# Loading the edge lists between the rounds of a node update instead of ahead of it, in a graph kernel on one core

## The chip, the cores and the metric

The kernel runs on one core of one Trainium2 chip. The metric is the device time of one execution in microseconds (us). Before the change the median of three runs is 7790.41 us (7787.62 to 7794.19).

## The reference, cut to what matters

12,500 nodes with 128 features, 212,500 edges sorted by destination. Two graph layers, each followed by a residual and a layer norm:

```python
# layer 0
h = silu(edge_rbf @ W1 + b1);  weights = h @ W2 + b2
aggregated = segment_sum(node_feats[col] * weights, row)
combined = concat([node_feats @ Wself + bself, aggregated])
x = layernorm(x + combined @ Wcat + bcat)
# layer 1
a_in  = seg_mean((x @ W_in.T  + b_in)[src],  dst)
a_out = seg_mean((x @ W_out.T + b_out)[dst], src)
x = layernorm(x + gru_cell(concat([a_in, a_out]), x))
```

## The kernel before, in words

The kernel is written by hand, engine by engine: each engine has its own list of instructions, and the order between engines is set only by semaphores that the instructions wait on. SP (SyncE) does nothing but issue transfers, in program order; a wait on SP therefore holds up every transfer that stands behind it.

The work goes through five stages, one after the other:

1. Tables and weights are prepared.
2. For all edges in 208 groups of 1024, the message of each edge is computed and scattered into the DRAM table `msgs`. Beside the 128 message values, each row of `msgs` carries two numbers of its edge, at columns 128 and 129.
3. The sums of layer 0 (`sums0`, V0 = 928 windows of 256 rows of `msgs`, 32 windows an iteration). SP and ACT load the windows (`row_loads`, L463 and L808), PE sums them with a one-hot matmul (L1679), and DVE adds the result into `acc_a` (L1234), counting up `add0_done`.
4. The node update (`update`): for 98 blocks of 128 nodes, in ITU = 7 rounds of two halves of SB = 7 blocks. SP loads a half with two transfers into one of the two halves of `ustage` (L493: old node features; L494: sums of layer 0), PE transposes the two 128x128 tiles of a block (L1698) and multiplies (L1706, L1707, L1708), ACT copies the transposed tiles (L831), DVE adds the residual (L1303, counting up `u_added`) and does the layer norm (L1249 to L1278), and POOL stores each finished half to the DRAM table `x1d` (L664). PE, ACT and DVE run their rounds as a loop.
5. The sums of layer 1: POOL gathers one row of `x1d` for each edge, 128 edges an instruction (L680, 3328 of them over two passes), PE and DVE sum them. After that come the GRU and the output.

The gathers need the source index of each edge, and the one-hots of their sums need its destination. Both stand in an SBUF ring `edge2` of LISTS = 256 tiles, filled by `list_load` (L475): it issues one transfer of 16 tiles (128 partitions x 16 x 8 bytes, 16 KB, L479), waits on SP until that transfer has landed (L480), and tells the other engines through `lists_in` (L481). `ahead` = LISTS // NT = 16 such loads fill the ring before the first gather; the later ones are issued during stage 5.

SP's order around the change is: the last `row_loads`, then the 16 list loads (L484), then a wait until DVE has made all 928 additions (`add0_done`, L496), then the loads of round 0 (`update_in(0)`), then a loop over rounds 1 to 6, and a wait for all stores of `x1d` (L500). In `update_in` the loads of half c wait until `u_added` says that half c - 2 has been added, since they go into its part of `ustage`; the first two halves wait for nothing.

`ustage` lies in the same memory as the windows and one-hots of stage 3; `edge2` has memory of its own.

Of the kernel before, what the change touches and what calls it, by code (L numbers as in the profile page):

```python
# [73 lines left out]
def need(eng, sem, value):  # L74

    if not isinstance(value, int) or value > 0:
        eng.wait_ge(sem, value)
# [9 lines left out]
def gnn_kernel(nc, x, src, dst, edge_attr, W1, b1, W2, b2, Wself, bself, Wcat, bcat,  # L87
# [22 lines left out]
    with ctx:  # L110
# [219 lines left out]
        IT0, IT1, ITU = V0 // NS, V1 // NT, NB // (2 * SB)  # L330
# [30 lines left out]
        def _(sp):  # L361
# [113 lines left out]
            def list_load(half, b):  # L475

                at = (half * GL + b) * NT % LISTS
                of = (dlist if half else msgs)[b * NT * P:(b + 1) * NT * P, (0 if half else D):(2 if half else D + 2)]
                sp.dma_start(edge2[:, at:at + NT, :], of.rearrange("(t p) c -> p t c", p=P)).then_inc(s["list_in"], 16)  # L479
                sp.wait_ge(s["list_in"], 16 * (half * GL + b + 1))  # L480
                sp.sem_inc(s["lists_in"], 1)  # L481

            ahead = LISTS // NT
            for b in range(ahead):  # L484
                list_load(0, b)

            sum_rows = acc_a[:, 0:NB * D].rearrange("p (n d) -> p n d", d=D)

            def update_in(it):
                for h in range(2):  # L490
                    c = 2 * it + h
                    need(sp, s["u_added"], (c - 1) * SB)
                    sp.dma_start(ustage[:, h, 0], xwin[bass.ds(c * (SB * P), SB * P), :].rearrange("(n p) d -> p n d", p=P)).then_inc(x_staged[h], 16)  # L493
                    sp.dma_start(ustage[:, h, 1], sum_rows[:, bass.ds(c * SB, SB), :]).then_inc(x_staged[h], 16)  # L494

            sp.wait_ge(s["add0_done"], V0)  # L496
            update_in(0)
            with sp.Fori(1, ITU) as it:
                update_in(it)
            sp.wait_ge(s["x1_out"], 16 * (NB // SB))  # L500

            sp.dma_start(iota_p, countd.rearrange("(o v) -> o v", o=1).to_broadcast([P, V1])).then_inc(s["count_in"], 16)
# [1297 lines left out]
```

## Time and profile before

| what | value |
| --- | --- |
| median of three runs | 7790.41 us |
| the profiled execution's own time | 7779.21 us |
| its span | 7777.6 us |
| mean granted TensorE clock | 0.693 |
| busy: PE, DVE, POOL | 4794.3, 4105.5, 4972.8 us |
| stage 3 ends (last addition of layer 0) | 2946.23 us into the span |
| stage 4, first matmul to first gather | 2976.58 to 3215.32 us |
| gathers (stage 5) | 3215.32 to 7417 us |

The span is the time from the first to the last instruction in the profile; the profiled execution's own time is 1.6 us longer, and 11.2 us under the median of the timed runs. Times of rows are us from the span's start. "SPq" in a row is SP issuing a transfer, not the transfer itself.

### The profile page before, as it was taken

Reading aid. Unit: us, or ns where it says so; the run is one execution under the profiler, and the core shown is the slowest. Engines: PE = TensorE matmul, PEld = TensorE weight load, DVE = VectorE, ACT = ScalarE, POOL = GpSimd, SP = SyncE. Lnnn points to the kernel's source line nnn. Section 1 sums busy time; section 2 is a strip of 40 time slices with the busy share of each in tenths; the row PEclk is TensorE's granted clock in tenths of the full one; section 3 lists DMA queues with packets and bytes.
Section 4 is the critical chain, followed back from the end, with each engine's and each line's share of the span. In section 5 each row is a group of like instructions: output and inputs, shape, how many; then the busy total and the mean of one; then the engine's idle time right before and its main releaser. Section 6 shows DMA issues by size and latency. Waiting matters only on the chain.

```text
span 7777.6 us, 125749 instructions
## 1 busy us (share of the span) xinstructions
PE 4794.3 (62%) x27084; PEld 4106.4 (53%) x27084; DVE 4105.5 (53%) x16890; ACT 871.4 (11%) x2004; POOL 4972.8 (64%) x5292
## 2 busy tenths in 40 slices
PE   5999999999997887633333533333333333333378
PEld 4777777777777886433333433333333333333344
DVE  6666666666667883543334643345443443333355
ACT  2232222223220001100000000000000000000023
POOL 2777777777772110477777777777777777777710
PEclk7788787778778995566556566556655566555689
DMA  3333333333336773222222222223222222222222
GB/s 103 107 113 111 109 113 109 110 111 114 110 111 210 224 222 80 69 53 54 53 54 54 51 54 54 54 53 54 54 54 54 51 54 54 54 54 54 53 66 75
DMA packets 904943, 659.10 MB, mean 85 GB/s; under 512 B 596575, under 2 KB 792278, under 8 KB 904204
## 3 DMA queue, kind: packets, MB, share of 16 engines
q0 software_dynamic: 163968, 348.11, 15.4%
q1 hardware_dynamic: 673820, 242.85, 13.4%
q10 hardware_dynamic: 67061, 67.20, 2.9%
q14 instruction: 74, 0.61, 0.0%
q8 instruction: 20, 0.33, 0.0%
HBM read 506.65 MB, written 138.17 MB: 83 GB/s over the span
## 4 chain that ended last, share of the span: by engine, by line
POOL 38%; PE 14%; issue 13%; DMA 2%; DVE 1%; DVEq 1%; POOLq 0%; ACT 0%; SPq 0%; ACTq 0%
POOL arena L680 38%; PE bank L1679 6%; PE bank L1727 1%; PE bank L1770 1%; PE bank L1708 1%; PE bank L1771 1%; PE bank L1772 1%; DVEq L351 1%; PE bank L1698 1%; DMA arena<-x1d,edge 1%; PE bank L1706 1%; DMA edge<-msgs 1%; PE bank L1707 1%; PE bank L1762 0%; PE bank L1769 0%
## 5 line engine op out<-in xcount | busy, mean ns | idle before, releaser
L680 POOL DMA_INDIRECT arena<-x1d,edge x3328 | 3188.6, 958 | 1017.5 <-issue 1008.1
L1727 PE MATMUL bank<-arena 128*128 x7040 | 1591.0, 416 | 2531.2 <-ACTq L844 1837.9
L1727 PEld LDWEIGHTS bank<-arena 128*128 128x128 f32 x7040 | 1477.6, 319 | 2644.8 <-issue 2644.8
L1385 DVE TENSOR_SCALAR arena<-iota_row,arena,edge 128x128 f32<-128x128 f32 x3520 | 1252.1, 360 | 2388.5 <-PE bank L1727 2307.9
L641 POOL DMA_INDIRECT msgs<-arena x1664 | 1649.5, 991 | 694.0 <-issue 496.1
L1651 PE MATMUL bank<-arena 128*128 (+1 forms) x3328 | 622.9, 345 | 0.6 <-DVE arena L1152 0.6
L1619 PE MATMUL bank<-arena 64*128 64x128 f32 x3328 | 605.5, 335 | 0.4 <-ACT arena L766 0.4
L1627 PE MATMUL bank<-w2s,acc_b 128*128 128x128 f32 x3328 | 583.1, 329 | 0.0
L1679 PE MATMUL bank<-arena 128*128 128x128 f32 x3712 | 506.7, 302 | 96.0 <-DVE arena L1217 95.9
L1651 PEld LDWEIGHTS bank<-arena 128*128 128x128 f32 x3328 | 527.2, 241 | 65.9 <-issue 32.7
L1627 PEld LDWEIGHTS bank<-w2s,acc_b 128*128 128x128 f32 x3328 | 495.0, 228 | 119.8 <-issue 119.8
L1679 PEld LDWEIGHTS bank<-arena 128*128 128x128 f32 x3712 | 492.3, 204 | 110.4 <-issue 101.3
L1619 PEld LDWEIGHTS bank<-arena 64*128 64x128 f32 x3328 | 511.0, 232 | 54.6 <-issue 23.0
L855 ACT ACTIVATE arena<-bank 128x384 f32<-128x384 f32 x98 | 47.7, 487 | 4246.8 <-PE bank L1763 4245.9
L1391 DVE TENSOR_TENSOR acc_b<-acc_b,bank 128x129 f32 x1760 | 496.0, 282 | 11.8 <-PE bank L1727 9.2
L1391 DVE TENSOR_TENSOR acc_a<-acc_a,bank 128x129 f32 x1760 | 494.4, 281 | 9.9 <-PE bank L1727 7.9
L1217 DVE TENSOR_TENSOR arena<-iota_row,arena 128x256 f32<-128x256 f32 x928 | 389.2, 420 | 80.8 <-issue 67.2
L1166 DVE CUSTOM_DVE_ANT_0 arena<-bank,earlier 128x128 bf16<-128x128 f32 x1664 | 381.0, 285 | 66.2 <-PE bank L1581 65.4
L652 POOL TENSOR_TENSOR arena<-arena 128x8 f32<-128x8 f32 x232 | 90.1, 389 | 487.2 <-DVE arena L1217 472.1
L1158 DVE TENSOR_TENSOR arena<-bank,arena 128x512 f32<-128x512 f32 x416 | 286.2, 688 | 202.8 <-PE bank L1627 201.2
L772 ACT ACTIVATE acc_b<-bank,b1c 128x512 f32<-128x512 f32 x416 | 285.9, 687 | 865.2 <-PE bank L1619 864.5
L783 ACT ACTIVATE arena<-bank 128x512 f32<-128x512 f32 x416 | 248.5, 597 | 295.4 <-PE bank L1651 294.2
(280 smaller groups left out, 4210.6 us busy)
## 6 DMA issues: line engine op xcount, KB each, us to landing
arena<-rows SPq DMA_DIRECT2D x208, 512.0 KB
arena<-msgs SPq DMA_DIRECT2D x464, 136.0 KB, 3.0
arena<-msgs ACTq DMA_DIRECT2D x464, 136.0 KB, 3.2
arena<-x1d,edge POOLq DMA_INDIRECT x3328, 2.5
msgs<-arena POOLq DMA_INDIRECT x1664
arena<-xwin SPq DMA_DIRECT2D x208, 64.0 KB
arena<-acc_a SPq DMA_DIRECT2D x28, 448.0 KB, 4.6
arena<-in_edge_attr_dram SPq DMA_DIRECT2D x207, 32.0 KB
```

The source lines that it names most:

```text
L641: pool.indirect_dma_start(msgs, bass.IndirectOffsetOnAxis(ap=pos[:, b, j:j + 1], axis=0), mrow[:, b, j, :], None).then_inc(scattered[b], 16)
L680: pool.indirect_dma_start(grow_t[:, sl, 0:D], None, x1d, bass.IndirectOffsetOnAxis(ap=edge2[:, odd * RING + sl, 1:2].bitcast(i32), axis=0) ...
L1158: v.tensor_tensor(mrow[:, b, 4 * h:4 * h + 4, 0:D], bank[2 + h][:, :].rearrange("p (j d) -> p j d", j=4), xjs[:, h, :].rearrange("p (j d) ...
L1166: last = v.tensor_tensor_reduce(out=junk[:, j, :], in0=bank[6][:, k * P:(k + 1) * P], in1=earlier[:, :], scale=1.0, scalar=0.0, op0=ALU.mu ...
L1217: v.tensor_tensor(oh0[:, (4 * q + k) % SO], iota_row[:, :].rearrange("p (o n) -> p o n", o=1).to_broadcast([P, 2, P]), local[:, q % 2, k, ...
L1385: last = v.tensor_scalar(oh1[:, q % 2, k, :], iota_row[:, :], blk_now[:, slot, q * TG + k:q * TG + k + 1], edge2_f[:, bass.ds(key_at[q * T ...
L1391: v.tensor_tensor(a, a, bank[q % 2 * 4 + k // 2][:, (k % 2) * 256:(k % 2) * 256 + CW], ALU.add).then_inc(s["add1_done"], 1)
L1619: last = mm(bank[h][:, k * P:(k + 1) * P], w1pad[:, 4 * h + k, :], attr_t[0:TG * A, :], start=True, stop=True)
L1627: last = mm(bank[2 + h][:, k * P:(k + 1) * P], ht[:, b, h, k * P:(k + 1) * P], w2s[:, :], start=False, stop=(k == 3))
L1651: last = mm(bank[4 + h][:, k * P:(k + 1) * P], wsel[:, b, j, :], win[:, b, bass.ds(wide * j, 1), :].rearrange("p o d -> p (o d)"), start=T ...
L1679: last = mm(bank[k % 8][:, 0:D], oh0[:, k % SO, i, :], mtile[:, k % S0, i, 0:D], start=(i == 0), stop=(i == 1))
L1727: last = mm(bank[q % 2 * 4 + k // 2][:, (k % 2) * 256:(k % 2) * 256 + CW], oh1[:, q % 2, k, :], grow[:, bass.ds(rows_at[q * TG + k], CW)], ...
```

## The change

The 16 list loads ahead of the update are removed. The loop over rounds 1 to 6 is written out in the program (as is round 0, which was already), so that SP's rounds differ: after the loads of round `it`, SP now makes a part of the list loads. With ahead = 16 and ITU = 7 these are loads 0 and 1 after round 0, 2 to 4 after round 1, 5 to 7 after round 2, 8 and 9 after round 3, 10 to 12 after round 4, 13 to 15 after round 5, and none after round 6. Each list load is the same as before, with its wait for landing. Nothing else is changed.

```diff
--- before.py
+++ after.py
@@ -481,8 +481,6 @@
                 sp.sem_inc(s["lists_in"], 1)
 
             ahead = LISTS // NT
-            for b in range(ahead):
-                list_load(0, b)
 
             sum_rows = acc_a[:, 0:NB * D].rearrange("p (n d) -> p n d", d=D)
 
@@ -494,9 +492,10 @@
                     sp.dma_start(ustage[:, h, 1], sum_rows[:, bass.ds(c * SB, SB), :]).then_inc(x_staged[h], 16)
 
             sp.wait_ge(s["add0_done"], V0)
-            update_in(0)
-            with sp.Fori(1, ITU) as it:
+            for it in range(ITU):
                 update_in(it)
+                for b in range(it * ahead // (ITU - 1), min((it + 1) * ahead // (ITU - 1), ahead)):
+                    list_load(0, b)
             sp.wait_ge(s["x1_out"], 16 * (NB // SB))
```

## Rows read from the trace of the kernel before

**Rows 1.** The page, costliest groups (line engine op, count | busy, mean ns | idle before).

```profile
L680 POOL DMA_INDIRECT arena<-x1d,edge x3328 | 3188.6, 958 | 1017.5 <-issue 1008.1
```

**Rows 2.** Chain of waits in order of time (start us, us, what), 2925 to 3216.

```profile
2925.55 3.60 DMA edge<-msgs
...
2969.07 2.71 DMA edge<-msgs
2972.28 4.17 DMA arena<-acc_a
...
3210.75 3.62 DMA x1d<-acc_a
...
3215.32 9.90 POOL arena L680
```

**Rows 3.** Timeline, all engines, 2905 to 3010 (start us, us, engine line op).

```profile
2925.55 43.89 SPq L479 DMA_DIRECT2D edge<-msgs  x16
...
2929.49 15.36 PE L1679 MATMUL bank<-arena 128*128 128x128 f32 x112 [1.92 <-DVE arena L1217]
...
2945.94 0.29 DVE L1234 TENSOR_TENSOR acc_a<-acc_a,bank 128x128 f32 x1 [0.20 <-DVE acc_a L1234]
2971.86 0.37 SPq L493 DMA_DIRECT2D arena<-xwin  x1
...
2976.58 1.09 PE L1698 MATMUL bank<-ident,arena 128*128 128x128 f32 x4 [31.73 <-DMA arena<-acc_a]
```

**Rows 4.** Timeline, all engines, 3040 to 3078.

```profile
3040.59 0.29 DVE L1303 TENSOR_TENSOR acc_a<-arena,bank 128x128 f32 x1 [0.79 <-PE bank L1708]
...
3041.07 0.38 SPq L493 DMA_DIRECT2D arena<-xwin  x1
```

**Rows 5.** Timeline of SP, 2985 to 3230.

```profile
2993.33 0.39 SPq L493 DMA_DIRECT2D arena<-xwin  x1
...
3008.91 0.49 SPq L494 DMA_DIRECT2D arena<-acc_a  x1
3026.04 0.39 SPq L493 DMA_DIRECT2D arena<-xwin  x1
```

**Rows 6.** Waits of SP, 2920 to 3220 (waited for: us in total, times, longest).

```profile
SPq L493 <- DVE acc_a L1303: 181.1, 12, 18.1
SPq L502 <- DMA x1d<-acc_a: 41.8, 1, 41.8
SPq L481 <- DMA edge<-msgs: 39.1, 16, 3.2
```

**Rows 7.** Line L494, its transfers over the whole span.

```profile
DMA to landing us min/median/max: 4.2/4.9/6.3
```

**Rows 8.** Timeline of PE, 3004 to 3030.

```profile
3007.79 1.11 PE L1698 MATMUL bank<-ident,arena 128*128 128x128 f32 x4
...
3011.46 0.79 PE L1708 MATMUL bank<-bias,ones 1*128 1x128 f32 x2
...
3013.65 0.79 PE L1708 MATMUL bank<-bias,ones 1*128 1x128 f32 x2
```

**Rows 9.** Waits of SP, whole span.

```profile
SPq L481 <- DMA edge<-dlist: 305.6, 102, 5.4
```

**Rows 10.** Busy time by stretch (stretch, length, busy of each engine, granted clock, DMA share, GB/s).

```profile
2888.00:2890.00 2.00, 0.05 (x1) 0.00 (x0) 0.17 (x1) 0.00 (x0) 0.00 (x0) 1.00 0.13 42
...
2892.00:2894.00 2.00, 2.00 (x12) 2.00 (x11) 2.00 (x9) 0.00 (x0) 0.42 (x1) 0.50 0.61 134
...
2949.00:2950.00 1.00, 0.00 (x0) 0.00 (x0) 0.00 (x0) 0.00 (x0) 0.00 (x0) 0.98 0.00 0
2950.00:2951.00 1.00, 0.00 (x0) 0.00 (x0) 0.00 (x0) 0.00 (x0) 0.00 (x0) 0.50 0.96 14
...
2976.00:2994.00 18.00, 17.37 (x64) 13.86 (x64) 3.75 (x18) 3.46 (x9) 0.00 (x0) 0.50 0.15 50
...
3157.00:3172.00 15.00, 14.83 (x54) 11.36 (x52) 7.81 (x37) 2.41 (x6) 0.94 (x1) 0.50 0.29 92
```

## The prediction

> **What bounds the kernel now.** I read the page first. Its costliest group is POOL's gathers, 3188.6 us busy over 3328 instructions [rows 1], and they cannot begin before the node update has stored all of `x1d`: the chain of waits goes from the last store (3210.75 plus 3.62) to the first gather at 3215.32 [rows 2]. So POOL bounds the later half of the span, and the stages before it simply add their length: a microsecond taken out between the last sum of layer 0 and the first store comes off the end.
>
> The chain was read second, around the change. It shows 16 pieces "DMA edge<-msgs" from 2925.55 on, the last ending at 2971.78, then the first update load [rows 2]. Read alone, it puts the list loads at 2971.86 - 2925.55 = 46.3 us of path. The timeline of all engines corrects that: while SP makes the list loads (the first is issued at 2925.55), PE still works until 2929.49 + 15.36 = 2944.85 and DVE makes its last addition until 2945.94 + 0.29 = 2946.23 [rows 3]. The update may not load before that addition, because its stage lies in the memory of the sums. The reader should see two overlapping covers: up to 2946.23 the list loads cost nothing, and only from there to 2971.86 does every engine stand behind them. PE's own row says the same, idle 31.73 us until 2976.58 [rows 3].
>
> The timelines and waits of the rounds came last. PE spaces its blocks 3013.65 - 3011.46 = 2.19 us apart [rows 8] and is busy 17.37 of 18 us and 14.83 of 15 us [rows 10]: the rounds are bound by PE. SP sits in them waiting 181.1 us in 12 waits [rows 6].
>
> **The change part by part.**
>
> *Removed: 16 list loads ahead of the update.* SP is then in its wait for the last addition when that comes. From an addition to a load that waits on it the trace shows 3041.07 - (3040.59 + 0.29) = 0.19 us [rows 4]. The first load is issued at 2946.23 + 0.19 = 2946.42 instead of 2971.86: 25.44 us earlier. From this issue to PE's first transpose it takes 2976.58 - 2971.86 = 4.72 us as before [rows 3], so PE starts at 2951.14. What is late next is this load's landing, which no edit touches. Bounds: not more than 25.63 (no latency at all), and not less than 25.44 - 1.4 = 24.0 if the load then lands as slowly as the slowest of its line, 6.3 against the usual 4.9 us [rows 7]. I take 25.4.
>
> *Added: two or three list loads behind the loads of rounds 0 to 5.* Each is one transfer and one wait on SP; behind that wait stand only the two loads of the next half. One list load takes 46.31 / 16 = 2.89 us from issue to issue [rows 2, 3], three take 8.7 us. In a round SP is free at 3008.91 + 0.49 = 3009.40 and has to issue next at 3026.04 [rows 5]: 16.6 us. So 8.7 us lie within SP's waits. From the other side: the first list could have to let the two loads issued just before it land, at most 6.3 us [rows 7], and each could take as long as the longest list wait of the span, 5.4 us, seen under the gathers [rows 9]: 6.3 + 3 x 5.4 = 22.5 us, 5.9 more than SP has. Then the next load goes out 5.9 us late, but it has room: the one issued at 2993.33 has both transfers issued within 0.6 us and landed by 2993.9 + 6.3 = 3000.2, and PE asks for it at 3007.79 [rows 5, 7, 8], 7.6 us later. PE would wait from 16.6 + 7.6 = 24.2 us of list work a round on. Both ends are under that, so this part costs 0. I expect it nearest to 6.3 + 8.7 = 15 us. Without that cover each us over 24.2 would cost a us in each round with three lists (four of them) and later in the others.
>
> The Trainium skill, "DMA: Bandwidth & Descriptors", section "Queues, rings and completion order", speaks here against the change: on each DMA engine, descriptors that one issuing engine's row holds are consumed in ring order, so a list load would go behind the bulk loads issued just before it. In the trace of before no list load stands behind an update load, so no run shows it yet. By that rule the 6.3 us ahead of the first list are there in full, and a round has 15 us of list work; without it, 8.7.
>
> *Moved past the lists: the first gathers' condition.* The last three list loads come after the second half of round 5. Rounds are 3026.04 - 2993.33 = 32.7 us apart and round 1 has its second half at 3008.9 [rows 5], so that is 3008.9 + 4 x 32.7 - 25.4 = 3114; even with 22.5 us of list work they have landed by 3137, over 50 us before the first gather would start (3215.32 - 25.4 = 3189.9), so nothing there becomes late. Nor does SP's wait for the stores, which lasts 41.8 us [rows 6].
>
> *Written-out rounds.* SP's address arithmetic between loads goes, and more instructions stand in a row. Either way it is under 1 us an issue (a load's issue row is 0.37 to 0.39 us [rows 3 to 5]) and lies in waits of 15.1 us on average, 181.1 / 12 [rows 6], with 7.6 us of room behind it. What it could gain or lose is thus off the path in both directions: I take 0.
>
> **Sum.** 25.4 - 0 - 0 = 25.4 us. Against the profiled execution: 7779.2 - 25.4 = 7753.8 us (its span 7777.6 to 7752.2). That execution lies 11.2 us under the median of the timed runs, and none of that lies between stages touched here, so I take the difference from the median: 7790.4 - 25.4 = 7765.0 us, 0.33% less.
>
> **The rivals.**
>
> *The clock stays up (faster still).* PE's granted clock is at its upper level, 2.4 GHz, until 2949.96 (0.98 of that us) and at 1.2 GHz afterwards, through all rounds [rows 10]. It fell 5.1 us after PE's last matmul. With the change PE stands idle only 2951.14 - 2944.85 = 6.3 us instead of 31.7. Were the clock still up then, and stayed up, a block would take 2.19 / 2 = 1.10 us at best; DVE, 7.81 busy of 15 us [rows 10], needs 1.14 a block and would bind. 98 x (2.19 - 1.14) = 103 us: 7790.4 - 25.4 - 103 = 7662 us. Against it: 6.3 us are more than the 5.1 after which it fell here, in stage 3 it fell at a shorter stop of PE (0.05 us busy from 2888 to 2890, and 0.50 from 2892 on), and in the rounds it stays at 0.50 although PE is busy 97% of the time. The Trainium skill, "TensorE: Matmul & The Clock Gate", section "Why this matters for your kernels", is the page behind this rival: it wants idle gaps between bursts kept short so that the rate does not drop back, and a TensorE that is kept busy to rise to full rate; for the second half the trace disagrees, with 0.50 beside 14.83 of 15 us busy.
>
> *The chain is right and the timeline wrong (faster).* All 46.3 us go: 7744.1 us. Against it: the update needs the addition that ends at 2946.23.
>
> *List loads hold up the rounds (no change, or slower).* Place: SP between the second half of a round and the first half of the next. If a list load takes y us there, a round with three needs 6.3 + 3y, and PE waits 3y - 17.9 us in each of four rounds: 12y - 71.6 in all, from y = 6.0 on. The gain is under 0.2% (15.6 us) from y = 6.8, and gone from y = 8.1. At 8.0 us the time is 7790.4 - 25.4 + 24.4 = 7789 us. At 9.5 us the loss is 42.4, and 1.1 in the round with two lists (6.3 + 2 x 9.5 = 25.3 against 24.2): 7790.4 - 25.4 + 43.5 = 7808.5 us, slower. For it: update loads, stores of `x1d` and lists share the DMA engines, and the waits for landing are in SP's order. Against it: DMA share is 0.15 to 0.29 in the rounds [rows 10], and the longest list wait anywhere is 5.4 us [rows 9].
>
> **How the numbers follow.** Forecast 84%, clock 5%, chain 2%, lists hold up with no change 5%, and slower 4%. A difference of 0.2%, 15.6 us, is about what can be told from no change. Faster: 84 + 5 + 2, less 1 for a forecast that measures just under the bound, 0.90; same 0.06; slower 0.04. The range is the forecast's own: 24.0 to 25.6 us gained, with about 3.3 us to either side for the spread of the timed runs (7787.62 to 7794.19) on each of the two medians, 7756 to 7776. It leaves out the clock, the chain, and the hold-ups, 16%.
>
> **What would show it.** Right: the first update load about 0.2 us after the last addition; PE's idle time before its first transpose near 6.3 us, not 31.7; the pieces "DMA edge<-msgs" gone from the chain; first gather at about 3190; block spacing still 2.19 us at a clock of 0.50; SP waiting for additions in every round, and PE never for a load after the first. Wrong: PE rows in the rounds that name an update load as releaser, list loads over 6 us, a clock of 1.00 in the rounds, or a first gather that comes earlier while the gathers take longer.

## The result

The changed kernel takes 7757.13 us (median of 6 runs, 7751.24 to 7765.55), the kernel before 7787.33 us (6 runs, 7775.68 to 7794.19). The ratio is 0.9964 with a 95% interval of 0.9951 to 0.9977: faster by 18 to 38 us, and the forecast of 25.4 us (a ratio of 0.9967) lies inside. The two medians differ by 30.2 us. The profiled execution has a span of 7759.2 us, 18.4 us under that of before.

The change acts in one stretch, from the end of the last addition of layer 0 to the first gather. It was 2946.23 to 3215.32, 269.1 us [rows 2, 3]. Now it is 2949.01 + 0.29 = 2949.30 to 3193.17, 243.9 us: 25.2 us shorter. The span gained less because the same code took 3.1 us more ahead of this stretch and 3.8 us more behind it (4566.0 against 4562.3 us from the first gather to the end). Over all twelve kernels of this document the part ahead ends between 2944.9 and 2956.9 and the part behind lasts 4558.1 to 4573.3 us. So experiments are judged by the stretch, which agrees within 1.0 us between kernels that should have the same one (before and e1, changed and e4), and whole times only where they were taken often.

Timeline of the changed kernel around the end of layer 0 (start us, us, engine line op; the last brackets give the idle time before and its releaser):

```profile
2949.01 0.29 DVE L1233 TENSOR_TENSOR acc_a<-acc_a,bank 128x128 f32 x1 [0.20 <-DVE acc_a L1233]
2949.33 0.41 SPq L491 DMA_DIRECT2D arena<-xwin  x1
...
2952.34 6.02 SPq L479 DMA_DIRECT2D edge<-msgs  x2
2954.44 1.09 PE L1697 MATMUL bank<-ident,arena 128*128 128x128 f32 x4 [6.52 <-DMA arena<-acc_a]
```

Here stood 16 list loads and an idle PE of 31.73 us [rows 3]. The update load now leaves 0.03 us after the addition, the first two lists follow behind it, and PE stands 6.52 us. The chain of waits of the changed kernel (start us, us, what) has lost its pieces "edge<-msgs" and goes from the update load through PE's rounds to the gathers:

```profile
2949.78 4.52 DMA arena<-acc_a
...
3188.60 3.62 DMA x1d<-acc_a
...
3193.17 9.89 POOL arena L679
```

The list loads are now beside the rounds. SP between the halves of round 1:

```profile
2986.48 0.57 SPq L492 DMA_DIRECT2D arena<-acc_a  x1
2987.10 8.74 SPq L479 DMA_DIRECT2D edge<-msgs  x3
3003.72 0.37 SPq L491 DMA_DIRECT2D arena<-xwin  x1
```

The third list is issued 8.74 us after the first began, lands about 4 us later, and SP still waits until 3003.72 for DVE's additions. SP's waits over the whole stretch, 2949 to 3193 (total us, times, longest), and then those of round 5 alone, 3117 to 3130:

```profile
SPq L491 <- DVE acc_a L1302: 118.1, 12, 14.0
SPq L481 <- DMA edge<-msgs: 59.1, 16, 6.1
SPq L501 <- DMA x1d<-acc_a: 42.1, 1, 42.1
```

```profile
SPq L481 <- DMA edge<-msgs: 10.8, 3, 6.1
```

The 181.1 us of waiting for additions [rows 6] have become 118.1 + 59.1 = 177.2: the lists moved into waits that SP had anyway. The three lists of round 5 took 10.8 us of waiting, 12.1 with three issues of 0.43 us, in a gap of 16.6 us [rows 5]; in the other rounds with three lists it is 11.0 to 12.4 us.

Busy time by stretch (columns as in [rows 10]) shows PE's clock:

```profile
2952.00:2953.00 1.00, 0.00 (x0) 0.00 (x0) 0.00 (x0) 0.00 (x0) 0.00 (x0) 1.00 1.10 408
2953.00:2954.00 1.00, 0.00 (x0) 0.00 (x0) 0.00 (x0) 0.00 (x0) 0.00 (x0) 0.52 0.93 289
...
2956.00:2974.00 18.00, 18.00 (x68) 14.41 (x67) 4.32 (x21) 3.06 (x8) 0.00 (x0) 0.50 0.20 21
3000.00:3180.00 180.00, 172.99 (x623) 136.04 (x623) 68.14 (x330) 44.28 (x94) 10.49 (x11) 0.50 0.31 80
```

It fell at about 2953.0, and PE began its first transpose at 2954.44. Then it stayed at its lower level (1.2 GHz, 0.50) through all rounds, as before. That margin of some 1.4 us made the clock worth an experiment of its own.

### The profile page after: what moved, and what is told of

It reads as the page before. It is cut to its first block, busy times and chain, and to the rows that moved or that the text cites. A ratio compares the mean times of both kernels' runs of the same rounds, so it can differ in the third digit from the quotient of the medians.

```text
span 7759.2 us, 125694 instructions
## 1 busy us (share of the span) xinstructions
PE 4814.9 (62%) x27084; PEld 4123.9 (53%) x27084; DVE 4108.2 (53%) x16890; ACT 870.7 (11%) x2004; POOL 4968.8 (64%) x5292
## 4 chain that ended last, share of the span: by engine, by line
POOL 39%; PE 14%; issue 13%; DVEq 1%; DVE 1%; DMA 1%; POOLq 0%; ACT 0%; ACTq 0%; SPq 0%
POOL arena L679 39%; PE bank L1678 6%; PE bank L1726 1%; PE bank L1769 1%; PE bank L1707 1%; PE bank L1770 1%; PE bank L1771 1%; DVEq L351 1%; PE bank L1697 1%; DMA arena<-x1d,edge 1%; PE bank L1705 1%; PE bank L1706 1%; PE bank L1761 0%; PE bank L1768 0%; POOLq L83 0%
## 5 line engine op out<-in xcount | busy, mean ns | idle before, releaser
L1726 PE MATMUL bank<-arena 128*128 x7040 | 1607.8, 420 | 2515.9 <-ACTq L843 1825.4
```

What stands on the lines that cost most here:

```text
L1726: last = mm(bank[q % 2 * 4 + k // 2][:, (k % 2) * 256:(k % 2) * 256 + CW], oh1[:, q % 2, k, :], grow[:, bass.ds(rows_at[q * TG + k], CW)], ...
```

## The experiments

In all experiment kernels PE takes the larger of zero and the tile count that it waits for in the sums of layer 1, which adds two register instructions a turn to a stage that the change doesn't touch. Stretches are, as above, from the end of the last addition to the first gather.

| kernel | last addition ends | first gather | stretch, us |
| --- | --- | --- | --- |
| before | 2946.23 | 3215.32 | 269.1 |
| changed | 2949.30 | 3193.17 | 243.9 |
| e1, written out, lists ahead | 2956.93 | 3227.06 | 270.1 |
| e2, lists behind the last addition | 2945.92 | 3235.95 | 290.0 |
| e3, all lists after round 0 | 2952.58 | 3219.51 | 266.9 |
| e4, loop, all lists after round 6 | 2949.48 | 3193.22 | 243.7 |
| e5, PE kept at work before round 0 | 2947.67 | 3178.18 | 230.5 |
| e6, bias by 128 rows | 2944.87 | 3089.08 | 144.2 |
| e7, e5 and e6 | 2948.72 | 3092.81 | 144.1 |
| e8, transposes as matmuls | 2949.33 | 3241.86 | 292.5 |
| e9, e6 with the lists of e4 | 2946.74 | 3071.51 | 124.8 |
| e10, e6 with the lists of before | 2946.58 | 3096.17 | 149.6 |

The theory was that the gain is the part of the list loads that stuck out past the last addition, and that lists cost nothing within the rounds while PE needs their time anyway. The first rival was the written-out rounds, the second the chain of waits read alone, the third lists that hold up the rounds.

In the code cuts below, `range(...)` stands for the bounds in the diff of the change and `.then_inc(...)` for the semaphore that an instruction counts up.

**e1: the rounds written out, nothing moved.**

```diff
+            for b in range(ahead):
+                list_load(0, b)
             sp.wait_ge(s["add0_done"], V0)
             for it in range(ITU):
                 update_in(it)
-                for b in range(...): list_load(0, b)
```

> The rounds are written out, but all 16 list loads stay ahead of the update as before. Measure: the stretch from the last addition of layer 0 to the first gather, 269.1 us before the change and 243.9 us after it. If the gain is the list loads that stuck out past the last addition, writing the rounds out does nothing: stretch 269 us, time within 0.2% of before. If the gain comes from the written-out rounds (address arithmetic, the loop's branch): 244 us.

The stretch is 270.1 us, and 10 runs against 15 of before give a ratio of 1.000 (0.9989 to 1.0011). Writing the rounds out does nothing; all of the gain comes from where the lists are.

**e2: the lists without cover.**

```diff
             sp.wait_ge(s["add0_done"], V0)
+            for b in range(ahead):
+                list_load(0, b)
             for it in range(ITU):
                 update_in(it)
-                for b in range(...): list_load(0, b)
```

> The 16 list loads are put between the wait for the last addition and round 0, so that nothing covers them. If 20.7 of their 46.3 us were covered by the sums of layer 0 before the change (timeline reading), the stretch grows from 269.1 to 289.8 us. If all 46.3 us were on the path before (reading of the chain of waits alone), there is no cover to lose: 269 us.

The stretch is 290.0 us, 20.9 more than before. PE's row in the waits (total us, times, longest) carries it; before it read 31.7:

```profile
PE bank L1697 <- DMA arena<-acc_a: 52.7, 1, 52.7
```

So about 20.9 of the 46.3 us that the chain of waits showed as "edge<-msgs" were covered, and only some 25.4 were to be had. The reading of the chain alone falls.

**e3: all lists in one gap.**

```diff
             for it in range(ITU):
                 update_in(it)
-                for b in range(...): list_load(0, b)
+                for b in range(ahead if it == 0 else 0):
+                    list_load(0, b)
```

> All 16 list loads go behind round 0. SP is then held about 16 x 2.9 + 3 = 49 us from 3 us after the last addition on, so the loads of half 2 go out at 52 us instead of 21.7. With the room that the prediction worked out (the load goes out earlier than PE asks for it) they land at about 58 us, PE asks at 36: PE stands 21 to 22 us, once, and the stretch is 265 to 266 us. If the late SP costs in full, 30.7 us: 275 us. If list loads between rounds are free however many: 244 us.

The stretch is 266.9 us. SP's timeline and PE's row in the waits:

```profile
2955.59 48.38 SPq L479 DMA_DIRECT2D edge<-msgs  x16
3006.46 0.37 SPq L491 DMA_DIRECT2D arena<-xwin  x1
```

```profile
PE bank L1697 <- DMA arena<-acc_a: 29.5, 2, 23.0
```

PE waits twice: about 6.5 us for the first load, as in the changed kernel, and 23.0 us for half 2, where 21 to 22 were expected. SP was some 32 us late (3006.46 instead of 21.7 us after 2952.58, which is 2974.3), so about 9 of those were room in the double buffer. The prediction had worked out 7.6 us of room with a landing of 6.3 us; with the usual landing of 4.9 us [rows 7] its working gives 9.0. The hold-up exists, and it begins where the prediction put it: after the room, not at the first microsecond.

**e4: the same gain with less.**

```diff
-            for it in range(ITU):
+            update_in(0)
+            with sp.Fori(1, ITU) as it:
                 update_in(it)
-                for b in range(...): list_load(0, b)
+            for b in range(ahead):
+                list_load(0, b)
```

> The rounds are a loop as before the change, and all 16 list loads follow the last round. POOL needs only the first list for its first gather, and the 49 us of list loads lie beside the 43 us in which the last round and its store finish. If only what sticks out on the path counts, the stretch stays at 244 us and the time is that of the changed kernel, although SP's first transfer for the sums of layer 1 goes out some 7 us later, since POOL has a ring of 128 tiles x 1.25 us = 160 us to fill first. If that later transfer is on the path, the stretch is 244 us but the end comes 7 us later.

The stretch is 243.7 us, the time 7759.91 us (6 runs), the ratio 0.9969 (0.9957 to 0.9982), not to be told from the change. Spreading the lists over the rounds buys nothing over putting them last, and SP's later first transfer for layer 1 costs nothing (4565.7 us behind the first gather, within the range above).

**e5 to e8: the clock.** The rival "the clock stays up" had been set aside because the clock would fall in 6.3 us of idle PE and because it stayed at 0.50 in rounds in which PE is busy 97% of the time. No row listed there said why it stayed down.

```diff
# e5
             pe.wait_ge(s["add0_done"], V0)
+            for k in range(24):
+                mm(bank[7][:, 0:D], ident[:, :], ident[:, :], start=True, stop=True)
# e6
-        bias0 = sb("bias0", [1, D])
+        bias0 = sb("bias0", [P, D])
+            st.link(v.memset(bias0[:, :], 0.0))
-                        mm(o, ones[0:1, :], bias0[0:1, :], start=False, stop=True).then_inc(...)
+                        mm(o, ones[:, :], bias0[:, :], start=False, stop=True).then_inc(...)
# e8
-  last = tr(bank[i % 2][:, c * P:(c + 1) * P], ustage[:, h, c, i % SB, :], ident[:, :])
+  last = mm(bank[i % 2][:, c * P:(c + 1) * P], ustage[:, h, c, i % SB, :], ident[:, :], start=True, stop=True)
```

> The changed kernel, with 24 extra 128x128 f32 matmuls of the identity on PE (results unused) after the last addition of layer 0, in the 6.5 us in which PE would stand idle. They test the rival 'the clock stays up': in the changed kernel the granted clock fell from its upper to its lower level 0.9 us before PE began its first transpose. If the rounds keep a clock that they are given, it stays at 1.00 in the rounds and the stretch from the last addition to the first gather falls from 243.9 us to between 140 and 200. If the rounds lose it by themselves, it is at 0.50 again within the first round or two and the stretch stays within 10 us of 244.

> The changed kernel, with the bias of each block added by a matmul of 128 rows (127 of them zeros in the bias tile) instead of 1 row: same result, same number of columns. PE's time a block stays at 2.19 us at the lower clock level. If the one-row matmul is what keeps the granted clock down in the rounds, it rises to 1.00 within them and the stretch falls from 243.9 us to between 140 and 200. If not, 0.50 throughout and 244 us.

> Both edits together: PE kept at work up to the first transpose, and the bias by 128 rows. If either alone lets the clock stay up, this does too (stretch 140 to 200 us). If both are needed, only this one shows 1.00 in the rounds. If neither matters, 0.50 and 244 us, within 10.

> The changed kernel, with the two transposes of a block written as ordinary f32 matmuls with the identity. Each is then two instructions of about 430 ns instead of one of 445 ns (lower level). If the clock stays at 0.50, a block costs PE 0.87 us more and the stretch grows by 98 x 0.87 = 85 us to about 329 us. If the transposes are what keeps the clock down, it rises to 1.00 and a block takes about (2.19 + 0.87) / 2 = 1.53 us: 244 - 98 x 0.66 = 179 us.

In e5 the stretch is 230.5 us, 13.4 less. Of the two expected results it is the second in its mechanism, as the rounds lost the clock by themselves, but the gain is outside the 10 us that went with it. (The 0.9 us between the fall of the clock and PE's first transpose in the expectation is a misreading: it is the 1.4 us shown above.) Busy time and PE's timeline around the end of round 0:

```profile
2965.00:2970.00 5.00, 5.00 (x33) 4.03 (x34) 2.35 (x13) 1.53 (x4) 0.00 (x0) 1.00 0.48 164
...
2972.00:2973.00 1.00, 0.00 (x0) 0.00 (x0) 0.29 (x3) 0.99 (x2) 0.00 (x0) 0.81 0.34 36
2973.00:2974.00 1.00, 0.83 (x4) 0.84 (x4) 0.00 (x0) 0.39 (x2) 0.00 (x0) 0.50 0.50 147
...
3050.00:3100.00 50.00, 48.60 (x177) 38.33 (x176) 19.64 (x95) 12.31 (x27) 2.83 (x3) 0.50 0.32 84
```

```profile
2966.97 0.48 PE L1709 MATMUL bank<-bias,ones 1*128 1x128 f32 x2
...
2968.20 0.48 PE L1709 MATMUL bank<-bias,ones 1*128 1x128 f32 x2
...
2973.17 0.80 PE L1707 MATMUL bank<-wcomb,arena 128*128 128x128 f32 x2 [1.61 <-ACT arena L830]
```

A clock that was up at the start stayed up through round 0, with blocks 1.23 us apart instead of 2.19. The 14 blocks of that round account for 14 x (2.19 - 1.23) = 13.4 us, the whole gain. The clock fell in the stop of 1.61 us at the border of the round, in which PE waits for ACT, and never rose again. So a clock that is up at the start is worth one round here, not the whole stretch.

In e6 a stop of this length no longer costs the clock. Busy time from the start of the rounds, and PE's blocks in round 0:

```profile
2952.00:2954.00 2.00, 2.00 (x11) 2.00 (x11) 0.29 (x1) 0.38 (x1) 0.00 (x0) 0.50 0.35 7
2954.00:2956.00 2.00, 2.00 (x14) 2.00 (x13) 0.71 (x4) 0.39 (x2) 0.00 (x0) 0.65 0.60 16
2956.00:2958.00 2.00, 2.00 (x20) 2.00 (x19) 1.37 (x9) 0.99 (x3) 0.00 (x0) 1.00 0.03 0
```

```profile
2959.79 0.39 PE L1708 MATMUL bank<-bias,ones 128*128 128x128 f32 x2
...
2960.68 0.39 PE L1708 MATMUL bank<-bias,ones 128*128 128x128 f32 x2
```

The clock rises within the first blocks, a block takes 0.89 us, and the stretch is 144.2 us, 99.7 less. It does not stay up throughout: PE later stands longer for a late update load, and from 2980 to 3000 the clock is 0.74 on average (PE's row, then busy time):

```profile
2985.27 1.11 PE L1698 MATMUL bank<-ident,arena 128*128 128x128 f32 x4 [4.76 <-DMA arena<-acc_a]
```

```profile
2980.00:3000.00 20.00, 13.34 (x90) 12.52 (x89) 8.64 (x46) 6.67 (x14) 2.02 (x2) 0.74 0.64 157
```

e7 has the same stretch within 0.1 us. Its round 0 is ahead by 1.8 us (the load of half 2 goes out 12.99 us after the last addition, in e6 14.77), but within the rounds PE then waits 14.4 us for update loads, in e6 17.7 - 6.2 = 11.5. So the warm start adds nothing while the lists stand in the rounds; what it is worth without them was not run. In e8 the clock stays at 0.50:

```profile
3000.00:3050.00 50.00, 49.02 (x180) 40.75 (x179) 14.38 (x70) 9.81 (x22) 2.02 (x2) 0.50 0.28 57
```

Its stretch grows to 292.5 us; the growth, 48.7 us or 0.50 a block, is less than the 0.87 expected, since the added instructions overlap (the four of a block take 1.22 us where the two took 0.69). The bias matmul of one row kept the clock down, and the transposes did not, as they are still there in e6. Whether it is the row count itself or the short stops that come with it (below) was not tried.

The Trainium skill, "TensorE: Matmul & The Clock Gate", section "Part 4: PE-mode transpose", says of transposes that the full rate does not engage for them. Beside ordinary matmuls e6 has them at 1.00, and without them e8 stays at 0.50.

The row count has a price beside the clock too. Over the changed kernel's rounds PE's weight loads for the bias waited 22.0 us on issue, 0.22 us a block (line, operation | busy us, mean ns | idle before):

```profile
L1707 PE MATMUL bank<-bias,ones 1*128 1x128 f32 x196 | 77.6, 497 | 0.0
...
L1707 PEld LDWEIGHTS bank<-bias,ones 1*128 1x128 f32 x196 | 48.8, 308 | 22.0 <-issue 22.0
```

**e9 and e10: the lists at the upper clock level.** In e6 the third rival came true. Its row of PE in the waits, and its chain of waits from round 1 to round 2 (start us, us, what), in which three lists, the load behind them and then PE follow each other:

```profile
PE bank L1698 <- DMA arena<-acc_a: 17.7, 5, 6.2
```

```profile
2966.74 5.42 DMA edge<-msgs
2972.24 4.26 DMA edge<-msgs
2976.58 2.89 DMA edge<-msgs
2979.97 5.17 DMA arena<-acc_a
2985.27 0.70 PE bank L1698 x2
```

Three lists take about 12 us, and a half now takes 7 to 9. e9 is e6 with the lists of e4, e10 is e6 with the lists where they were before the change.

> The bias by 128 rows, the rounds as a loop, and all 16 list loads behind the last round. With the bias by 128 rows alone, PE waited 17.7 us in the rounds for update loads, and the chain of waits led through the list loads on SP (16.3% of the stretch). If the list loads hold up rounds that run at the upper clock level, taking them out brings the stretch from 144.2 to about 126 us, and the time to about 7787 - (269.1 - 126) = 7644 us. If the update loads themselves are too slow for such rounds, PE goes on waiting and the stretch stays at about 144 us. If SP's later first transfer for the sums of layer 1 counts now (list loads end some 20 us after the last store), the end comes up to 20 us later.

> The bias by 128 rows, with the order of the kernel before the change: all 16 list loads ahead of the wait for the last addition, and the rounds as a loop. If the list loads cost 25.4 us there and hold up no round, the stretch is 25.4 + 126 = 151 us, so that at the upper clock level the change is worth 151 - 144 = 7 us instead of 25.4. If moving them is worth 25 us at any speed of the rounds, it is 169 us.

e9 has a stretch of 124.8 us and takes 7631.45 us (5 runs, ratio 0.9812, 0.9799 to 0.9826); PE waits for update loads 6.5 us in all, 6.4 of them ahead of round 0, and the clock stays up (one stretch of several):

```profile
PE bank L1699 <- DMA arena<-acc_a: 6.5, 2, 6.4
```

```profile
2985.00:3005.00 20.00, 17.89 (x158) 17.42 (x157) 14.52 (x76) 9.92 (x23) 2.86 (x3) 1.00 0.57 191
```

SP's first transfer for layer 1 goes out at 3096.07, 24.6 us behind the first gather, and the part from the first gather on lasts 4558.1 us, the shortest of all, so the late transfer costs nothing; that POOL's ring has room for it is the expected reason and was not tried by itself. e10 has 149.6 us. At the upper level the change as made is thus worth 149.6 - 144.2 = 5.4 us, and putting the lists last 149.6 - 124.8 = 24.8. What the lists cost within e6's rounds, 144.2 - 124.8 = 19.4 us, is more than PE's 11.5 us of waiting there; the clock lost in those waits goes with it. And the bias by 128 rows is worth 118.9 us with the lists last (e4 to e9) and 119.5 us with the lists ahead (before to e10). e9 beats both kernels, by some 151 us and 126 us.

## Why the prediction was right, and where it missed

*Removed list loads.* Forecast 25.44 us between 24.0 and 25.63; the stretch shrank by 25.2. e2 shows the cover and e1 that no other part of the edit works. The parts of the term were off and partly cancelled: the wait's latency is 0.03 us instead of 0.19 (2949.33 after 2949.30), and from issue to transpose it takes 5.11 us instead of 4.72.

*Lists within the rounds.* Cost 0, as forecast: PE waits for a load once, 6.5 us. The size of the list work missed. It was taken to be nearest to 15 us a round, with 6.3 us ahead of the first list; it is 11.0 to 12.4. The first list of a round waits 4.9 to 6.1 us in all, where a list ahead of the rounds waited 3.2 at most [rows 6], so what the update loads put ahead of it is about 3 us. One of the prediction's signs of being wrong, list loads over 6 us, thus showed in round 5 without PE waiting for it. The Trainium skill, "DMA: Bandwidth & Descriptors", section "Queues, rings and completion order", states that on each DMA engine descriptors are consumed in ring order. The trace agrees in that the list right behind the loads is the slow one in each round, but not with the whole landing of 6.3 us that the prediction derived; whether the order alone or the traffic of the loads delays it was not tried. The threshold with its room in the double buffer held in e3: 23.0 us of waiting where SP was some 32 us late.

*From the stretch to the time.* 7753.8 us was forecast for a profiled execution and 7760.8 measured, 7765.0 for the median and 7757.1 measured. The step "7779.2 - 25.4" took one execution's other stages as fixed; they moved by 3.1 and 3.8 us here. The medians differ by 30.2 us where the stretch gives 25.2, and the other 5 us lie within the spread of the runs. The range of 7756 to 7776 held the median only at its lower edge, and by luck: its own working, a gain of 24.0 to 25.6 us and twice 3.3 us to either side, gives 7758.2 to 7773.0, which would have missed 7757.1.

*The clock rival.* Right that the clock falls before PE starts and stays down. But its reason was only observed (0.50 beside a busy PE), not explained, and the prediction listed no row that could have told. The margin at the start was thin: the clock fell about 5.1 us after PE's last matmul (2947.92), and PE came 6.5 us after it. The price of 103 us for full-clock rounds came near e6's 99.7 us by luck. Its working had the block of 2.19 us at the upper level, and e5 has such blocks 1.23 us apart; e6 also shortens the block and loses 19.4 us to the lists. Nor did DVE bind at 1.14 us a block: that was read from one stretch of 15 us, and over 180 us of rounds DVE is busy 68.14, about 0.88 us a block. In e9 a round takes 15.1 us, 1.08 a block, with blocks 0.89 us apart, DVE busy 11.5 us and PE stopping for ACT.

*The rival that lists hold up the rounds* did not happen at this speed of the rounds, and did at double speed (e6). Its condition, more list work than SP's gap in the round plus the room behind it, is the right one; the prediction only let the list's duration vary, not the round's.

## What to carry to other kernels

A chain of waits names what ended last, not how much of it was exposed: put a timeline of all engines beside it and subtract what still runs, here about 21 of 46.3 us. Small transfers with a wait each are free in another loop as long as their sum stays under the gap in which that loop's issuer waits anyway, plus the room behind it, so they belong where no period depends on them (e4, e9: last), not merely where there is room today. An engine that is busy at half its clock is a finding to explain: here one matmul of one row in a block held the rounds at 0.50, and 127 rows of zeros were worth 99.7 us, four times the change under study, and some 119 where no list stood in the rounds. By estimate 47 us of that, 98 x 0.48, would come from the shorter block at the lower level alone.

## What was not expected of the hardware

- At the same 128 columns a bias matmul of 1 row made a block 2.19 us at the lower level, and 128 rows made it 1.71 us there (e6, from 2989.22 to 2990.93, transpose to transpose), so the row count costs 0.48 us a block beside the clock.
- With the one-row matmul, PE stayed at 0.50 through the rounds though busy 172.99 of 180 us, held 1.00 for a round when it came in at 1.00 (e5), and lost it in a stop of 1.61 us. With 128 rows, stops of the same length did not cost the clock in e9, which has 1.00 in each stretch from 2965 to 3045; a stop of 4.76 us did in e6.
- Three list loads within a round took 9.6 to 11.0 us in e6 from the first issue to the end of the last, and 8.7 to 9.9 in the changed kernel: list work hardly depends on the speed of the rounds, so at the upper level SP set their pace.
